# Context attention of the first layer: keys in strips of 32 rows, small tiles for the maxima, fp16 projections, splits on GpSimd, no loop

## The diff under test

The queries are projected into strips of 32 rows, one strip per group of four heads, and kept once (QC); GpSimd copies them into a block layout per batch (QD). Keys lie in the same strips: 8 rows of high part, 8 of low, 8 of high again, and one row of ones. The maxima of a unit come from four matmuls of 24 rows by 64 query columns, on two row strips and two column halves, into two banks, and VectorE reduces both banks at once in pieces of 400 or 401 columns. The key and value projections are sums of three fp16 products, for which GpSimd splits the context and the weights; ScalarE copies the fp32 keys to SBUF and GpSimd splits them there. The last product of the stage is done for two batches at a time in most cases (9 groups for 16). Quantising the second layer's weights moves from step 0 to the step before last, the negative maxima go out in four copies instead of one, the two blocks of the stage become one, and all 19 steps are unrolled.

```diff
+KPIECES4 = [(0, 401), (401, 400), (801, 400), (1201, 400)]
+UNITS = [(jp, hp, n) for jp in range(2) for hp in range(2) for n in range(4)]
+NU = len(UNITS)
+OWN = {11: 2, 12: 2}
+NOWN = sum(OWN.values())
+MAXSLOTS = 9
+KSLOT = {1: 0, 2: 1, 3: 2, 4: 3}
+VSLOT = {5: 0, 6: 1, 7: 2, 8: 3}
+ABSSLOT, TURN, FIN = 9, 10, 12
+KXN = 12 * 16
+MN = 4 * 16
+STEPS = B + 3
+VW = 34
+GROUPS = [(0, 1), (2, 3), (4, 5), (6, 7), (8, 9), (10, 11), (12, 13), (14,), (15,)]
+GROUP_ENDING = {g[-1]: i for i, g in enumerate(GROUPS)}
+SLOT_IN_GROUP = {b: g.index(b) for g in GROUPS for b in g}
...
+            for s in range(B + 1):
+                b0, b1 = s, s - 1
+                if b0 + 2 < B:
+                    sp.wait_ge(split_done, 2 * b0 + 2)
+                    sp.wait_ge(absd, b0 + 1)
+                    sp.dma_start(CT[b0 % 2][:, :],
+                                 d["ctxT"][:, (b0 + 2) * KV:(b0 + 3) * KV]).then_inc(ct_full[b0 % 2], 16)
+                if b0 < B:
+                    sp.wait_ge(k2_done, 4 * b0 + 4)
+                    if b0 < 3:
+                        sp.wait_ge(kx_ones, b0 + 1)
+                    else:
+                        sp.wait_ge(s_full, 26 * (b0 - 2))
+                    if b0 >= 1:
+                        sp.wait_ge(kx_full, KXN * b0)
+                    for t, src in enumerate((K1, K2, K1)):
+                        for hh in range(4):
+                            sp.dma_start(KX[b0 % 3][32 * hh + 8 * t:32 * hh + 8 * t + 8, :, :],
+                                         src[b0 % 2][32 * hh:32 * hh + 32, :]).then_inc(kx_full, 16)
+                if b1 >= 0:
+                    sp.wait_ge(mrow_ready, b1 + 1)
+                    sp.wait_ge(qd_done, b1 + 1)
+                    if b1 >= 1:
+                        sp.wait_ge(m_full, MN * b1)
+                    for hh in range(4):
+                        sp.dma_start(QD[b1 % 2][32 * hh + 24:32 * hh + 25, :, hh * T:(hh + 1) * T],
+                                     k.mrow[2 * hh:2 * hh + 2, :]).then_inc(m_full, 16)
+            sp.wait_ge(m_full, MN * B)
...
+            def largest(b, i):
+                jp, hp, n = UNITS[i]
+                o, w = KPIECES4[n]
+                if i == 0:
+                    pe.wait_ge(kx_full, KXN * b + KXN)
+                if b > 0 or i >= 2:
+                    pe.wait_ge(mx_red, NU * b + i - 1)
+                for r in range(2):
+                    for half in range(2):
+                        own = slice(32 * (2 * hp + r), 32 * (2 * hp + r) + 24)
+                        last = nc.tensor.matmul(PS[64 * half:64 * half + 64, 2 * (i % 2) + r, 0:w],
+                                                QC[own, b, 2 * jp + half, :], KX[b % 3][own, 2 * jp + half, o:o + w],
+                                                start=True, stop=True)
+                last.then_inc(mx_full, 1)
...
+                            pe.wait_ge(kf_done, 4 * b0 + n)
+                        for m, (wt, ct) in enumerate(((k.WH, CH), (k.WL, CH), (k.WH, CL))):
+                            last = nc.tensor.matmul(PJ[:, 0:w], wt[:, 0:C], ct[b0 % 2][:, o:o + w], start=(m == 0),
+                                                    stop=(m == 2))
+                        last.then_inc(kp_full, 1)
...
+                    if c == FIN and fin_of(s) is not None:
+                        g = GROUPS[fin_of(s)]
+                        w = len(g) * T
+                        pe.wait_ge(po_evac, b3 + 1)
+                        if 0 <= b1 < B:
+                            pe.wait_ge(mrow_ready, b1 + 1)
+                        if fin_of(s - 1) is not None:
+                            pe.wait_ge(fin_done, fin_of(s - 1) + 1)
+                        if s == STEPS - 1:
+                            pe.wait_ge(k.s_rest, 16 * len(k.loads_rest))
+                        for part in range(2):
+                            for h in range(4):
+                                last = nc.tensor.matmul(PJ[:, 256 * part:256 * part + w], k.pick[:, part, h, :],
+                                                        k.R[:, h, 0:len(g), :].rearrange("p s q -> p (s q)"),
+                                                        start=(h == 0), stop=(h == 3))
+                        last.then_inc(fin_full, 1)
...
+                    if b0 < B and c in KSLOT:
+                        n = KSLOT[c]
+                        o, w = KPIECES[n]
+                        act.wait_ge(kp_full, 4 * b0 + n + 1)
+                        if b0 >= 1:
+                            act.wait_ge(k2_done, 4 * (b0 - 1) + n + 1)
+                        nc.scalar.copy(KF[:, o:o + w], PJ[:, 0:w]).then_inc(kf_done, 1)
...
+            def reduce_unit(b, i):
+                jp, hp, n = UNITS[i]
+                vec.wait_ge(mx_full, NU * b + i + 1)
+                nc.vector.tensor_reduce(k.MP[:, 4 * hp + jp:4 * hp + jp + 3:2, n],
+                                        PS[:, 2 * (i % 2):2 * (i % 2) + 2, 0:KPIECES4[n][1]], AX.X,
+                                        ALU.max).then_inc(mx_red, 1)
...
+                    if s == STEPS - 2 and c == 1:
+                        weight_sums(k, vec)
+                    if s == STEPS - 2 and c == 2:
+                        weight_scales(k, vec)
+                        vec.wait_ge(k2_done, 4 * B)
+                    if s == STEPS - 2 and c >= 3:
+                        for piece in k.ternary[(c - 3) * len(k.ternary) // (NC - 3):
+                                               (c - 2) * len(k.ternary) // (NC - 3)]:
+                            quantise_weight(k, *piece)
...
+            def split(b):
+                pool.wait_ge(ct_full[b % 2], 16 * (b // 2) + 16)
+                if b >= 2:
+                    pool.wait_ge(vp_full, 4 * (b - 1))
+                nc.gpsimd.tensor_copy(CH[b % 2][:, :], CT[b % 2][:, :]).then_inc(split_done, 1)
+                pool.wait_ge(split_done, 2 * b + 1)
+                nc.gpsimd.tensor_tensor(CL[b % 2][:, :], CT[b % 2][:, :], CH[b % 2][:, :],
+                                        ALU.subtract).then_inc(split_done, 1)
+
+            def key(b, n, o, w):
+                pool.wait_ge(kf_done, 4 * b + n + 1)
+                if n == 0 and b >= 2:
+                    pool.wait_ge(kx_full, KXN * (b - 1))
+                nc.gpsimd.tensor_copy(K1[b % 2][:, o:o + w], KF[:, o:o + w]).then_inc(k1_done, 1)
+                pool.wait_ge(k1_done, 4 * b + n + 1)
+                nc.gpsimd.tensor_tensor(K2[b % 2][:, o:o + w], KF[:, o:o + w], K1[b % 2][:, o:o + w],
+                                        ALU.subtract).then_inc(k2_done, 1)
+
+            def spread(b):
+                if b == 0:
+                    pool.wait_ge(q_done, 4)
+                    pool.wait_ge(qd_zero, 2)
+                if b >= 2:
+                    pool.wait_ge(s_full, 26 * (b - 1))
+                pool.wait_ge(split_done, 2 * min(b + 2, B))
+                for hh in range(4):
+                    own = slice(32 * hh, 32 * hh + 32)
+                    last = nc.gpsimd.tensor_copy(QD[b % 2][own, :, hh * T:(hh + 1) * T], QC[own, b, :, :])
+                    if hh < 3:
+                        k.p.step(last)
+                last.then_inc(qd_done, 1)
+                pool.wait_ge(qd_done, b + 1)
...
+            for j in range(3):
+                nc.gpsimd.memset(KX[j][:, :, :], 1.0).then_inc(kx_ones, 1)
+                if j == 0:
+                    split(0)
+            pool.wait_ge(v_ones, 3)
+
+            for s in range(B + 1):
+                b0, b1 = s, s - 1
+                if b1 >= 0:
+                    spread(b1)
+                for n, (o, w) in enumerate(KPIECES):
+                    if b0 < B:
+                        key(b0, n, o, w)
+                if b0 + 1 < B:
+                    split(b0 + 1)
...
+        k.QC = sb("QC", [P, B, 4, T], F16)
+        k.QD = [sb(f"QD{j}", [P, 4, 256], F16) for j in range(2)]
+        k.KX = [sb(f"KX{j}", [P, 4, KV], F16) for j in range(3)]
+        k.VX = [sb(f"VX{j}", [P, NC * 4 * VW + 24]) for j in range(3)]
+        k.CT = [sb(f"CT{j}", [KD, KV]) for j in range(2)]
+        k.CH = [sb(f"CH{j}", [KD, KV], F16) for j in range(2)]
+        k.CL = [sb(f"CL{j}", [KD, KV], F16) for j in range(2)]
+        k.KF = sb("KF", [P, KV])
+        k.K1 = [sb(f"K1_{j}", [P, KV], F16) for j in range(2)]
+        k.K2 = [sb(f"K2_{j}", [P, KV], F16) for j in range(2)]
```

More of the change, by code:

```diff
@@ L177, in _ @@
             pe.wait_ge(k.s_first, 16 * len(k.loads_first))
-            ln_tensor(k, pe, k.PS[:, 0:2, :])
-            for g in range(4):
+            ln_tensor(k, pe, PS[:, 0:2, :])
+            pe.wait_ge(w_split, 3)
+            for j in range(4):
+                if j >= 2:
+                    pe.wait_ge(q_done, j - 1)
                 for half in range(2):
-                    pe.wait_ge(k.ln_cols, 2 * k.ln_round + half + 1)
-                    last = nc.tensor.matmul(k.PS[0:96, 2 * (g % 2) + 2 + half, :], k.WqT3[:, g, :],
+                    if j == 0:
```

(150 more changed lines are left out.)

385 lines of the change are left out of this document (113 added, 272 removed).

## What the kernel has to compute

```python
# x: (16, 64, 128), ctx_768: (16, 1601, 96)
q = layernorm(x) @ Wq.T                       # 128 -> 128
k = ctx_768 @ Wk.T                            # 96 -> 128
v = ctx_768 @ Wv.T
# split into 16 heads of 8 channels
attn = einsum('bhqd,bhkd->bhqk', q, k) / sqrt(8)
attn = softmax(attn, axis=-1)
out = einsum('bhqk,bhkd->bhqd', attn, v)
x = x + merge_heads(out) @ Wo.T
...   # five more stages, unchanged
```

## The kernel as it stood

| what | value |
|---|---|
| median time, 3 runs | 1169.84 us |
| the profiled execution's own span | 1169.7 us |
| TensorE busy over the span | 906.7 us (78%) |
| VectorE busy | 733.3 us (63%) |
| ScalarE busy | 544.8 us (47%) |
| GpSimd (POOL) busy | 128.3 us (11%) |
| 0 to 555 us, which holds the attention: PE, DVE, ACT, POOL busy | 494.7, 354.8, 295.9, 26.4 us |
| starts of the copy of the maxima row (L311), one per batch | 85.1, 112.5, 140.8, 168.5, 196.2, 235.8, 263.6, 291.2, 329.1, 356.9, 384.6, 423.6, 451.3, 479.0, 506.5 us and one more |
| GpSimd from 100 to 540 us | no instruction |

### Profiler output for the unedited kernel

One profiled execution on the slowest core, in us unless ns is written; L12 is line 12 of the kernel. 1 busy time (PEld: TensorE's weight loads), 2 busy tenths in 40 slices (PEclk: granted clock), 3 DMA queues, 4 the chain that ended last, 5 costly groups with the idle time before them and its releaser, 6 DMA issues. The chain is left out here.

```text
span 1169.7 us, 24126 instructions
## 1 busy us (share of the span) xinstructions
PE 906.7 (78%) x9069; PEld 576.3 (49%) x9072; DVE 733.3 (63%) x1175; ACT 544.8 (47%) x950; POOL 128.3 (11%) x136
## 2 busy tenths in 40 slices
PE   3689997999799799998697662545558969936597
PEld 1336665566466466665234531111435838714386
DVE  5577776477577477771357554989864443363996
ACT  2116664566466366665420001979553514433333
POOL 2510000000000000000018000222320000000820
PEclk9559999899899899999678566555558989966698
DMA  5323222122223023210000004800000000005000
GB/s 181 84 47 78 69 65 65 44 65 65 54 69 72 24 69 73 53 23 2 0 1 2 1 1 120 217 0 0 1 0 1 2 1 2 1 1 218 1 2 19
DMA packets 17250, 52.40 MB, mean 45 GB/s; under 512 B 4608, under 2 KB 6784, under 8 KB 16512
## 3 DMA queue, kind: packets, MB, share of 16 engines
q1 hardware_dynamic: 17152, 50.95, 16.5%
HBM read 30.70 MB, written 0.52 MB: 27 GB/s over the span
## 5 line engine op out<-in xcount | busy, mean ns | idle before, releaser
L437 ACT ACTIVATE PB<-PS 128x512 f32<-128x512 f32 (+1 forms) x416 | 225.7, 594 | 173.9 <-PE PS L351 172.9
L486 DVE TENSOR_REDUCE MP<-PS 128x1 f32<-128x1024 f32 x128 | 156.0, 1219 | 48.4 <-PE PS L397 47.8
L351 PE MATMUL PS<-QX,KX 97*128 (+2 forms) x832 | 134.4, 282 | 18.6 <-issue 17.0
L397 PE MATMUL PS<-KX,QX 96*128 96x512 f16 (+1 forms) x512 | 128.7, 356 | 6.7 <-DVE MP L486 5.5
L332 PE MATMUL PS<-PB,VX 128*32 128x192 f32 (+1 forms) x1664 | 110.3, 340 | 0.6 <-ACT PB L437 0.6
L490 DVE TENSOR_REDUCE MP<-PS 128x1 f32<-128x577 f32 x128 | 96.0, 750 | 16.5 <-PE PS L397 15.7
L351 PEld LDWEIGHTS PS<-QX,KX 97*128 97x128 f16 (+1 forms) x832 | 67.7, 101 | 51.3 <-issue 20.1
L397 PEld LDWEIGHTS PS<-KX,QX 96*128 (+1 forms) x512 | 49.9, 104 | 65.2 <-issue 37.7
L367 PE MATMUL PS<-CT,pack_first 96*128 96x512 f32 (+1 forms) x128 | 65.9, 600 | 17.7 <-PEq L164 6.1
L475 DVE TENSOR_TENSOR K<-PS,K 128x512 f16<-128x512 f32 x64 | 36.9, 576 | 67.3 <-ACT K L445 67.3
L376 PE MATMUL PS<-pack_first,CT 96*128 96x128 f32 (+1 forms) x416 | 64.8, 298 | 2.9 <-ACT VX L457 2.2
(11 more groups left out here) (299 smaller groups left out, 1566.0 us busy)
## 6 DMA issues: line engine op xcount, KB each, us to landing
KX<-K SPq DMA_DIRECT2D x192, 100.1 KB, 2.2
CT<-in_ctxT SPq DMA_DIRECT2D x16, 600.4 KB, 4.4
VS<-in_ctxT SPq DMA_DIRECT2D x16, 600.4 KB, 5.2
pack_early<-in_pack_early SPq DMA_DIRECT2D x1, 2125.5 KB, 13.8
W<-in_W1T SPq DMA_DIRECT2D x1, 2048.0 KB, 9.7
W<-in_W2T SPq DMA_DIRECT2D x1, 2048.0 KB, 13.4
VX<-in_pack_raw SPq DMA_DIRECT2D x1, 1152.0 KB, 9.3
lists<-in_lists SPq DMA_DIRECT2D x1, 1024.0 KB, 4.2
```

Source lines behind the costliest of these rows:

```text
L351: last = nc.tensor.matmul(PS[0:rows_of(c), 4 + half, 256 * (g % 2):256 * (g % 2) + 256], KX[j2][:, g, c * P:c * P + rows_of(c)], QX[:, bas ...
L397: last = nc.tensor.matmul(PS[:, n, 0:w], QX[0:96, bass.ds(bm, 1), p // 2, (p % 2) * P:(p % 2 + 1) * P] .rearrange("p b n -> p (b n)"), KX[ ...
L437: nc.scalar.activation(PB[(j2 + c) % 3][0:kv, BANK * half:BANK * half + BANK], PS[0:kv, 4 + half, :], ACT.Exp, scale=scale).then_inc(exp_d ...
L486: nc.vector.tensor_reduce(k.MP[:, p, 0:1], src, AX.XY, ALU.max).then_inc(mx_red, 1)
```

## Measured

New time over old: 1.1758, so slower.

The kernel after takes 1376.56 us (median of 4 runs, 1368.5 to 1378.36) against 1169.42 us for the kernel before (median of 4 runs); the ratio is 1.1758, with a 95% interval from 1.1718 to 1.1798. The profiled execution after has a span of 1376.6 us.

The account below looks back on a forecast made before the run. The prediction took TensorE to bound the first-layer context attention once its pipeline is full. Its sum was 1169.8 - 33 (jumps) - 43 (16 batches x 2.7) - 5 (quantisation) = 1089 us; it said 1085 us, range 1040 to 1130.

Parts of the forecast that it names:

- The unrolled program has no jump: -33 us.: In the first-layer context attention, three loop jumps cost some 33 us; unrolling removes them, saving 33 us.
- The projections, the small tiles and the final products: TensorE work per batch: fp16 projections save 2 us, side-by-side maxima tiles 2 us, fewer final products 0.9 us; near 23 us remain.
- The 0.9 us for the final products: End of the attention stage: fewer final products save TensorE 0.9 us a batch.
- The rival that I named for a slower kernel: Small maxima tiles run one after the other: 5 us more a batch, step 32 us, kernel 1200 us; slower: chance 0.07.
- Four 1601-element passes and the query copies cost some 14 us a batch, hidden.: POOL's new splits, at 724 ns a cast and 1307 ns a subtraction of 512 elements: some 14 us a batch, hidden.
- The chain grows: Keys pass through POOL before twelve copies, the maxima row leaves late in four copies: waits of 2 us a batch.
- The move of the weight quantisation, -5 us.: Quantisation leaves the first step for the drain, about 10 us; new POOL preparations take half back, net 5 us saved.
- the prediction's sum of 1089 us: Whole kernel: 1169.8 less 33 for jumps, 43 for 16 batches at 2.7 us, and 5 for quantisation.

## Afterwards

### Why the prediction was wrong

I forecast 1085 us, from 1040 to 1130, and gave a slower kernel a chance of 0.07; it took 1376.6 us, 207 us more than before. The main cause is the shape of the DMA copies that put the split keys into their strips: each of 12 copies a batch writes 32 source rows into 8 rows of the key tile, where the kernel before wrote 32 rows, and into 8 rows the copies move only 60 GB/s, against 122 GB/s before. The 1.2 MB of a batch take 24.7 us from the first issue to their use; TensorE stood still for 14.3 us a batch on average, 229.0 us in all 16 against 0.3 us before. With these copies alone made 32 rows wide, bytes and number unchanged, the kernel took 1104.7 us (a probe, in which the keys don't lie where their queries expect them); with the narrow copies alone put into the kernel before, that one took 1348.6 us instead of 1170.3.

- **"The unrolled program has no jump: -33 us."** Right. In the kernel after no step is longer by a loop's jump, and with wide copies fourteen steps took 358.7 us against 421.4 us before, of which the jumps were 33.
- **The projections, the small tiles and the final products leave TensorE near 23 us a batch, a batch at 25 us.** Nearly right but for the copies: with wide copies a batch took 25.6 us, with TensorE busy for 24.5 us of it (191.4 of 200 us), so more work and less wait than in the sum. The small tiles do run side by side: eight matmuls of 400 columns in 0.53 us, four in 0.36 us. The 0.9 us for the final products, which none of the rows read before shows, came: 16 matmuls in 2.00 us for one batch before, in 2.05 us for two after. What the projections and the tiles each gave was not measured apart. The rival that I named for a slower kernel, small tiles one after the other, did not come; the kernel was slower by another mechanism.
- **"Four 1601-element passes and the query copies cost some 14 us a batch, hidden."** Right. GpSimd's splits take 609 ns and 1156 ns for 512 columns, GpSimd was busy for 11.8 us a batch with wide copies (92.3 of 200 us), and in one step the key copies start 10.2 us after the first scores (334.46 to 344.61 us), no later than the 10.7 us of the kernel before (266.05 to 276.75 us).
- **"The chain grows: keys pass through POOL before twelve copies [...] I expect waits of 2 us a batch."** This is the step that failed. It lengthened the chain by GpSimd's passes and by the number of maxima copies, and took the twelve key copies over at their old duration, because their number and bytes are the same. The diff showed that their destination goes from 32 rows to 8; that was not priced. Measured, the wait was 14.3 us a batch and not 2, and with the destination back at 32 rows it was 0.5 us.
- **The clock, not in the sum at all.** While it stands still for the copies, TensorE's granted clock falls to 0.50, its lower level, and over the next 8.2 us of work it is 0.59 on average: the part of the step after the wait took 8.22 us, and 5.85 us at full clock with wide copies. So 13.8 us of wait saved brought 17.1 us a batch, of which these two stretches account for 16.2.
- **The move of the weight quantisation, -5 us.** About right: with wide copies the first copy of the maxima row, which goes out late in each step, came 2.9 us sooner than before (82.2 against 85.1 us), and what follows the fifteenth took 1.7 us less; in the kernel after the first came 12.4 us later (97.5 us).

The difference adds up: fourteen steps of 42.7 instead of 30.1 us are 176 us, the time up to the first copy of the maxima row 12 us, and what follows the fifteenth copy of the maxima row 18 us (681.4 against 663.2 us), 207 us in all. With wide copies the kernel, at 1104.7 us, would have been 16 us above the prediction's sum of 1089 us and inside its range. A second suspect was the load of a later batch's context, which runs beside the key copies: issued only behind them, in one run, it left the kernel at 1366.5 us and 211.4 us of waits for the copies.

### What to carry to other kernels

Price a copy by its shape on both sides, not by its bytes: twelve copies of 100 KB took 11 us into 32 rows each and 24 us into 8 rows each, from the first issue to the use of the keys. When a layout is packed to serve one engine (here 8-row strips, so that four small matmuls run side by side, which worked), look at what it does to the copies that fill it, and whether the reader of those copies has that much slack in its program order. A wait of TensorE can cost more than its length, since the work after it may run at the lower clock: here 13.8 us of wait came with 3.3 us more, 2.4 us of them seen in the 8.22 us after it.

### What the runs showed of the hardware that was not expected

The rate of the copies within SBUF goes with the number of rows written. Into 8 rows the 8 engines of a copy moved 60 GB/s, all busy; into 16 rows 16 engines moved 117 to 122 GB/s, all busy; into 27 rows 9 engines moved up to 130 GB/s without being all busy. A DMA engine that counts as busy moves very different amounts: 7 GB/s an engine into 8 or 16 rows, 14 GB/s into 24 or 32, 20 GB/s into 27 (9 engines). That is some 7 GB/s for each row that an engine writes, if the rows are split evenly over a copy's engines, which is an estimate. So the busy share of the DMA engines does not tell how much they move. Where the limit sits, in a port or in the row itself, these runs don't tell, and the copies into 24 rows or more never had all their engines busy.

The Trainium skill, "SBUF — State Buffer", section on the DMA port swizzle, says that the bandwidth of a copy goes with the number of ports that its partitions reach, four neighbouring partitions to a port and 27.2 GB/s each; an estimate by it is 54 GB/s for 8 aligned rows and 109 GB/s for 16. The windows in which all engines were busy lie above that by 7 to 12% (60, and 117 to 122), and by 20% with narrow copies in the kernel before (65).

The number of engines is not a fixed 16: by the completion packets a copy into 8 rows had 8 engines, of 24 rows 12, of 27 rows 9, of 16 and 32 rows 16. The Trainium skill, "DMA: Bandwidth & Descriptors", section on why a DMA increments its semaphore by 16 and not by 1, gives the rule: the largest number up to 16 that divides the slowest dimension of both sides. All five shapes here agree with it; the runs add that this number was not what cost the time, as 9 engines moved 130 GB/s into 27 rows and 16 engines 117 to 122 GB/s into 16.

The clock fell after much shorter waits than 14 us. With copies into 16 rows, TensorE stood still from 293.5 to 295.6 us, and the next 8.38 us had a granted clock of 0.59. With copies of 24 rows it stood still for 0.68 us and, after 2.0 us of work, for 0.47 us, and then had the lower clock:

```profile
254.76 0.53 PE L304 MATMUL PS<-KX,QC 24*64 24x401 f16 x8 [0.68 <-DMA KX<-K]
...
257.19 0.46 PE L304 MATMUL PS<-KX,QC 24*64 24x400 f16 x4 [0.47 <-DVE MP L449]
```

```profile
258.00:262.00 4.00, 4.00 (x45) 2.11 (x38) 2.34 (x4) 1.55 (x3) 0.24 (x1) 0.50 0.59 154
```

With copies into 32 rows the same wait of 0.47 us for VectorE, with none for the copies before it, left the clock at 1.00.
